# Feed-forward stage: the weight merges in twos, VectorE's additions placed between the two evictions

### What is the reference?

```
g   = gate(x).mean(axis=1)                       # batch x 8
mW1 = W1 + einsum('be,efh->bfh', g, TW1)         # weights of each batch element
mW2 = W2 + einsum('be,ehf->bhf', g, TW2)
u   = gelu(einsum('bsh,bfh->bsf', x, mW1) + mb1)
out = einsum('bsf,bhf->bsh', u, mW2) + mb2
x   = x + tanh(g_ffn) * out
```

### What does the change do?

In both phases TensorE issues two merges in a row and then what stood between and behind them: two hidden groups in phase one, four output pairs in phase two. VectorE's instructions in phase two keep their order (eviction of a unit, two additions), now written out for two units at a time; in phase one nothing of VectorE's changes.

```diff
                 def chunk(c):
                     for u in range(U2):
                         merged2(c, u)
-                    for p in range(PAIRS):
-                        if p % 2 == 0:
-                            merged1(c + 1, p // 2)
+                    for p in range(0, PAIRS, 4):
+                        merged1(c + 1, p // 2)
                         added(c, p)
+                        added(c, p + 1)
+                        merged1(c + 1, p // 2 + 1)
+                        added(c, p + 2)
+                        added(c, p + 3)
...
                 def chunk(c, first, final):
                     for g in range(NG):
-                        merge2(c, g)
+                        if g % 2 == 0:
+                            merge2(c, g)
+                            merge2(c, g + 1)
...
                     for p in range(PAIRS):
-                        if p % 2 == 0 and not final:
+                        if p % 4 == 0 and not final:
                             merge1(c + 1, p // 2)
+                            merge1(c + 1, p // 2 + 1)
```

### Where does the old version spend its time?

How to read it: one execution, slowest core, us unless ns; L and a number is a source line. 1 busy time by engine, 2 the same in 40 slices (tenths; PEclk the granted TensorE clock), 3 DMA queues, 4 the chain that set the end, 5 groups by cost and what they waited for, 6 DMA issues and landing times. The chain is left out here.

```text
span 1428.2 us, 32631 instructions
## 1 busy us (share of the span) xinstructions
PE 1324.7 (93%) x12672; PEld 923.5 (65%) x12672; DVE 981.9 (69%) x1646; ACT 665.4 (47%) x1436; POOL 558.0 (39%) x831
## 2 busy tenths in 40 slices
PE   3687999999999997699999999999999799999997
PEld 2455577777777775367766676766776574555555
DVE  6767656765676567588888888888887554445444
ACT  4433322112112212478878787787877554122221
POOL 0566888888882002533232332323331183000000
PEclk9989999999999999599999999999999799999998
DMA  8404354545451202955566655566552000000000
GB/s 230 107 1 137 98 170 133 161 137 164 137 162 64 66 1 46 174 88 89 89 104 104 100 89 89 98 103 101 95 89 34 2 1 0 14 14 13 26 13 26
DMA packets 92773, 120.25 MB, mean 84 GB/s; under 512 B 7414, under 2 KB 78899, under 8 KB 90348
## 3 DMA queue, kind: packets, MB, share of 16 engines
q1 hardware_dynamic: 83436, 87.82, 30.9%
q0 software_dynamic: 9216, 30.73, 7.7%
HBM read 96.42 MB, written 22.10 MB: 83 GB/s over the span
## 5 line engine op out<-in xcount | busy, mean ns | idle before, releaser
L1169 DVE TENSOR_REDUCE s_neg_max<-banks 112x3 bf16<-112x1461 f32 (+1 forms) x192 | 290.2, 1511 | 45.2 <-PE banks L1283 44.6
L1085 ACT ACTIVATE s_prob<-banks 128x448 f32<-128x448 f32 x512 | 272.4, 544 | 91.8 <-PE banks L1309 76.9
L641 DVE TENSOR_TENSOR s_m<-banks,s_base 128x512 f32<-128x512 f32 x256 | 164.7, 686 | 128.4 <-PE banks L792 128.3
L1309 PE MATMUL banks<-s_q_t,s_k_t 112*128 112x112 bf16 x2048 | 186.6, 215 | 1.1 <-ACT s_prob L1085 1.0
L1309 PEld LDWEIGHTS banks<-s_q_t,s_k_t 112*128 112x128 bf16 x2048 | 124.3, 98 | 72.8 <-issue 50.0
L792 PE MATMUL banks<-s_gate_sel,s_tw 64*128 64x256 f32 x1024 | 146.7, 406 | 1.0 <-DVE s_m L641 0.8
L815 PEld LDWEIGHTS banks<-s_x_t,s_m 128*128 128x128 f32 x1024 | 119.1, 191 | 21.4 <-issue 20.9
L815 PE MATMUL banks<-s_x_t,s_m 128*128 128x112 f32 x1024 | 130.5, 280 | 0.1
L832 PE MATMUL banks<-s_m,s_act_t 128*112 128x256 f32 x512 | 128.5, 388 | 0.6
L1323 PE MATMUL banks<-s_prob,s_v 128*32 128x112 f32 (+1 forms) x4096 | 125.7, 263 | 0.7 <-ACT s_prob L1085 0.7
L732 ACT ACTIVATE s_act_t<-banks,s_bias 128x112 f32<-128x112 f32 x256 | 69.6, 354 | 98.9 <-PE banks L815 98.8
(11 more groups left out here) (270 smaller groups left out, 2311.6 us busy)
## 6 DMA issues: line engine op xcount, KB each, us to landing
k_parts<-s_k_split POOLq DMA_DIRECT2D x64, 281.2 KB, 3.7
s_k_t<-k_parts SPq DMA_DIRECT2D x32, 562.5 KB, 8.0
s_tw<-in_tw SPq DMA_DIRECT2D x16, 1024.0 KB, 5.0
s_k_raw<-in_ctx_k POOLq DMA_DIRECT2D x64, 187.5 KB, 3.8
s_k_t<-k_parts SPq DMA_DIRECT2D x32, 375.0 KB, 5.4
s_v_raw<-in_ctx SPq DMA_DIRECT2D x32, 256.0 KB
s_src<-in_ctx SPq DMA_DIRECT2D x8, 896.0 KB, 15.4
s_k_t<-k_parts SPq DMA_DIRECT2D x32, 187.5 KB, 9.2
```

The lines of the kernel that those rows point to most:

```text
L641: nc.vector.tensor_tensor(dst[:, :, :, rows_], got, base[:, :, rows_].unsqueeze(2).broadcast_to([P, 2, B, HR]), ALU.add).then_inc(S["merge ...
L1085: nc.scalar.activation(prob[t % 2][:, c, :], w.bank(SCORE + n % SRING, P, TILE), ACT.Exp, scale=DH ** -0.5).then_inc(S["exp_done"], 1)
L1169: nc.vector.tensor_reduce(neg_max[half][:, ROWS + first:ROWS + end, 0], w.banks[0:T, MAX:MAX + end - first, 0:NKEY], AX.X, ALU.max, negate ...
L1309: last = nc.tensor.matmul(w.bank(SCORE + n % SRING)[:, s * T:(s + 1) * T], k_t[k][0:ROWS_MAX, h, c * P:(c + 1) * P], q_t[k][0:ROWS_MAX, h, :],
```

### How fast was the old version?

| | |
|---|---|
| time, median of 3 runs | 1434.84 us |
| the profiled execution | 1429.99 us, span 1428.2 us |
| PE, DVE, ACT, POOL busy | 93%, 69%, 47%, 39% |
| merge matmuls (L792), 8 a unit | x1024, mean 406 ns |
| hidden matmuls (L815), 16 a group | x1024, mean 280 ns |
| output matmuls (L832), 4 a pair | x512, mean 388 ns |
| merge evictions (L641), 2 a unit, on DVE | x256, mean 686 ns |
| additions to the residual (L660), on DVE | x128, mean 746 ns |

### What happened to the run time?

The kernel now needs 1.3% less time.

The changed kernel takes 1412.93 us, median of four runs (1409.65 to 1415.31), against 1432.87 us of the kernel before in the same comparison (1426.0 to 1436.14): ratio 0.9865, 95% interval 0.9822 to 0.9909, that is 13 to 26 us less. The forecast was 1422 us (1414 to 1433): the direction holds, the time lies 1.1 us under the range. Executions of the same kernel differ by up to 11 us, and the longer ones have a lower TensorE clock on the mean.

What follows compares the result with a forecast made beforehand. The prediction took TensorE as the limit, losing time at each change between merges and other matmuls. Some 9 us from phase one and 4 us from phase two, together 13 us, gave 1422 us, range 1414 to 1433.

Steps and rivals of the forecast that it cites:

- TensorE is the limit, so only fewer changes help: Where the change acts: TensorE busy throughout at full granted clock, VectorE two thirds; time falls only if TensorE needs less.
- A merge followed by another group costs 0.2 us: Merge to next group: 1.06 us measured, against 0.84 us without a change; about 0.2 us saved per two units.
- Another group followed by a merge costs 0.09 us: Hidden group to next merge: 1.97 us measured, against 1.88 without a change; 0.09 us saved per two units.
- the 1.88 of the sum: Phase one: time a hidden group would take without a change, from matmuls beginning 0.117 us apart.
- some 9: Phase one: nothing is in the way, so 32 twosomes gain some 9 us.
- In phase two the third of four output pairs waits for the first one's addition and gives 0.13 us back: Phase two, two banks: third pair begins about 1.95 us after the first instead of 1.82; 0.15 us left per twosome.
- VectorE's work is tight but enough: Phase two: VectorE has 5.5 us of work in about 5.8 us, tight but enough.
- Together 13 us, so 1422 us: Whole kernel: some 9 us from phase one and 4 us from phase two, together 13 us, giving 1422 us.
- The feared other side: Merge behind merge saves nothing; phase two waits for VectorE, 6.4 us a twosome, about 1444 us; slower by over 0.5%: 0.06.

### Why the forecast had the direction right and the size too small

The main cause of the gain is that TensorE loses 0.38 us around every stretch of half-row matmuls (the merges), about 0.19 us going in and 0.19 coming out, and the change halves the number of stretches, from 120 to 60 in the loop over the chunks. The feed-forward stage took 376.1 us instead of 391.3 in the traces. Sixty stretches fewer at 0.38 us would be 22.8 us; in phase two a wait for a PSUM bank takes back 0.3 us in each of 28 twosomes (two merges and the hidden groups or output pairs behind them), 8.4 us, which leaves 14.4 of the 15.2 measured. Two runs show that the cost lies in this change of form. With the merges done by half as many matmuls over all 128 rows, which take as long (half of the products are then left out), the one-by-one order of before took 45 us less (0.38 us a unit). With each unit of phase one cut into two stretches and no other work added, the stage grew by 25.5 us (0.40 us for each added stretch).

Point by point:

- "TensorE is the limit, so only fewer changes help": right. In a window in the middle of the stage it was busy for 50 of 50 us before and for 49.85 after, at a granted clock of 1.00 (2.4 GHz) both times, with 346 matmuls instead of 333.
- "A merge followed by another group costs 0.2 us": right, two merges took 1.93 us instead of 2 x 1.06.
- "Another group followed by a merge costs 0.09 us": this is the step that failed, a term at half its size. It measured 0.19: two hidden groups took 3.75 us instead of 3.94. The forecast took the spacing of matmuls from their recorded durations, (2.04 - 0.28) / 15 = 0.117 us, and so counted part of the loss as matmul time; with all merges on full rows the hidden group took 1.77 us to the next merge, not the 1.88 of the sum. Phase one therefore saves 0.38 us for each of 32 twosomes, 12.2 us instead of "some 9". With the merges in twos in phase one alone, the stage took 11.8 us less and the kernel 1418.55 us, ratio 0.9908 (0.9877 to 0.9939).
- "In phase two the third of four output pairs waits for the first one's addition and gives 0.13 us back": the wait is right, its size not. The third pair began 1.96 to 2.02 us after the first, close to the 1.95 forecast, but without the wait it would have begun after about 1.73 (two pairs with all merges on full rows), not 1.82; four banks for the output pairs shortened the four pairs from 3.93 to 3.64 us. So 0.3 us go back and 0.08 us remain, 2 us over 28 twosomes instead of 4. With the merges in twos in phase two alone, the stage took 3.2 us less, ratio 0.9971 (0.9952 to 0.999). Here two errors partly cancelled, by luck: the change was put at 0.29 us and is 0.38, the wait at 0.13 and is 0.3.
- "VectorE's work is tight but enough": right for the order that the change chose, additions between the two evictions. With both evictions first, the kernel took 1428.9 us, nearly the time before, since the third pair came 2.54 us after the first. VectorE's total work was the same, so its order decided it, not its load. (The forecast's terms for VectorE's work add up to 5.56 us, not 5.5.)
- "Together 13 us, so 1422 us": the stage gave 15.2, so this error is 2 us, and by itself it would not have left the range: 1434.84 - 15.2 is 1419.6 us. The rest, some 7 us, lies in the other stages, which the forecast put at no change and no scatter. The kernel before came to 1432.87 us in the comparison instead of 1434.84, and the medians differ by 20 us (19 when both were measured again with more executions; 95% intervals 13 to 26 and 13 to 20 us). Two profiled executions of the changed kernel have the same 376.1 us in the stage and spans 6.5 us apart. Where both kernels had the same mean granted clock (0.967 to 0.969), the medians differ by 14.7 us, so these further 4 to 5 us go with the clock of the other stages. Whether the change has a part in that clock stays open. The range of 1414 to 1433 had no room for it.

The feared other side, a merge behind a merge that saves nothing and a phase two of 6.4 us a twosome, did not occur (5.86 us); it was also added up wrongly, since 12 us on 1434.84 are 1447 us and not 1444. How large phase two's gain can be was hidden by the two output banks: with four, the kernel took 1407.09 us; with merges in fours in phase one besides, ScalarE's table loaded early and no needless wait, 1399.56 us.

### What carries over to other kernels?

Where TensorE alternates matmuls on half the rows with matmuls on all rows, count the stretches as well as the matmuls, and group them as far as the PSUM banks allow; in this kernel one stretch less was worth 0.38 us as long as nothing else waited. Take the cost of a change from the distance between group starts and a stream that has no changes in it, not from recorded matmul durations. After grouping, look for what the alternation had covered: a bank that is used again sooner, an eviction that comes later, a table load.

### What did the runs show that was not expected?

- Changing in either direction costs the same, about 0.19 us between the starts of the groups, though the trace shows idle weight loading (0.33 us) in phase one only on the way from the merges to the full-row matmuls. With merges on all rows, the next weights began to load 0.21 us before their first matmul.
- ScalarE loads its gelu table once in every chunk, eight times 1.28 us, though the chunk loop uses no other function. With merges in twos the load cost TensorE nothing; with fours TensorE stood idle for 0.76 us behind it. A one-column activation at the top of the loop moved it to where ScalarE is idle.
